# Covariance attention: where the last image's projections stand among its expands

### What is the reference?

```python
# x: (16, 256, 128, 128) f32, seen as 16 images of C=256 channels and m=16384 pixels; IC=32
g_x = einsum('ic,bcm->bim', g_w, xf) + g_b
t   = einsum('ic,bcm->bim', theta_w, xf) + theta_b
mu  = mean(t, axis=-1)
sigma = (einsum('bim,bjm->bij', t, t) / m - mu[:, :, None] * mu[:, None, :]) / sqrt(ic)
attn  = softmax(sigma, axis=-1)
y   = einsum('bij,bjm->bim', attn, g_x)
out = einsum('ci,bim->bcm', w_w, y) + w_b + xf
```

### What was edited?

In the last image four tiles' y are made before and around the softmax, not two. Tiles 2 and 3 are put into the two halves of `shift`, and so are tiles 6 and 7 later. Behind the last image's expands, both projections of tile n + 4 stand behind both expands of tile n, where one projection of tile n + 2 stood behind each expand. The order of the other images stays, but for `moments_of(0, 5)`, which comes ahead of `theta(0, 6)` in the first image.

```diff
+    SHIFTED_LAST = LAST_IMAGE - 1, LAST, 1, 1
+        def ahead(image):
+            return 4 if image == LAST_IMAGE else 2
+
+        def y_of(image, n):
+            if n % ahead(image) < 2:
+                return y_sb[:, n % 2, :]
+            return shift[:, bass.ts(n % 2, CHUNK)]
...
# TensorE
-                        mm = pe.matmul(ps_out[:, half, c, :], v_sb[rows, bass.ts(k, P)], y_sb[rows, n % 2, :],
+                        mm = pe.matmul(ps_out[:, half, c, :], v_sb[rows, bass.ts(k, P)], y_of(image, n)[rows, :],
...
-                project(image, 1, 1)
+                project(image, ahead(image) - 1, 1)
...
-            def last_tile(image):
+            def last_tiles(image):
+                moments_of(image, LAST - 2)
+                for n in range(ahead(image) - 2):
+                    for k in range(KB):
+                        project(image, n, k)
+                theta(image, LAST - 1)
                 for k in range(KB):
-                    project(image, 0, k)
+                    project(image, ahead(image) - 2, k)
                 moments_of(image, LAST - 1)
                 theta(image, LAST)
-                project(image, 1, 0)
+                project(image, ahead(image) - 1, 0)
                 moments_of(image, LAST)
                 attention(image)
...
             for n in range(TILES):
                 for k in range(KB):
                     expand(LAST_IMAGE, n, k)
-                    if n + 2 < TILES:
-                        project(LAST_IMAGE, n + 2, k)
+                if n + 4 < TILES:
+                    for k in range(KB):
+                        project(LAST_IMAGE, n + 4, k)
...
# ScalarE
+                if image == LAST_IMAGE and 2 <= n < 4:
+                    act.wait_ge(shift_added, MADE[SHIFTED_LAST])
-                act.activation(y_sb[:, n % 2, :], ps_y[:], ACT.Identity, bias=g_bias[:]).then_inc(y_ready, 1)
+                act.activation(y_of(image, n), ps_y[:], ACT.Identity, bias=g_bias[:]).then_inc(y_ready, 1)
...
-                copy_y(image, 1)
+                copy_y(image, ahead(image) - 1)
-            def last_tile(image):
-                copy_y(image, 0)
+            def last_tiles(image):
+                for n in range(ahead(image) - 2):
+                    copy_y(image, n)
+                copy_t(image, LAST - 1)
+                copy_y(image, ahead(image) - 2)
                 copy_t(image, LAST)
                 attention(image)
...
             for n in range(TILES):
                 copies_wy(LAST_IMAGE, n)
-                if n + 2 < TILES:
-                    copy_y(LAST_IMAGE, n + 2)
+                if n + 4 < TILES:
+                    copy_y(LAST_IMAGE, n + 4)
```

More of the change, by code:

```diff
@@ L307, in both_phases @@
                         theta(image + 1, n - LAG)
[L308 to L311, removed]
+                last_tiles(image + 1)
             pe.wait_ge(weights_loaded, 2 * 16)
             pe.wait_ge(constants_ready, 2)
-            for n in range(LAST):
+            for n in range(LAST - 1):
                 theta(0, n)
@@ L318, in _ @@
                     moments_of(0, n - 1)
-            last_tile(0)
+            last_tiles(0)
             for image in range(LAST_IMAGE):
@@ L381, in both_phases @@
                         copy_t(image + 1, n - LAG)
-                for n in range(TILES - LAG, LAST):
-                    copy_t(image + 1, n)
-                last_tile(image + 1)
+                last_tiles(image + 1)
             act.dma_start(weights_sb[:], weights).then_inc(weights_loaded, 16)
```

### Where does the old version spend its time?

The page is one execution under the profiler, slowest core; times in us unless marked ns, Lnnn a source line. Parts: engine busy times, 40 slices in busy tenths (PEclk is TensorE's granted clock), DMA queues, the critical chain, the costliest instruction groups (busy, mean ns, idle before and its releaser), DMA issues.

```text
span 1288.0 us, 17448 instructions
## 1 busy us (share of the span) xinstructions
PE 1048.5 (81%) x7392; PEld 358.4 (28%) x7392; DVE 575.9 (45%) x605; ACT 332.1 (26%) x456; POOL 450.2 (35%) x381
## 2 busy tenths in 40 slices
PE   5898978879688796877969779698796977969775
PEld 1332323323222232222323223222232222322221
DVE  1363635526264362543626436254362643626434
ACT  1232322213122231222313223122131322313233
POOL 0152533415244151442514415144151442514337
PEclk9999999979999898999989989889898988989988
DMA  9999999999999999999999999999999999999969
GB/s 392 421 417 425 426 426 427 426 427 425 426 426 426 426 426 426 426 426 416 423 426 424 427 403 426 426 409 426 416 422 425 421 425 416 415 426 420 425 283 392
DMA packets 73997, 538.14 MB, mean 418 GB/s; under 512 B 8224, under 2 KB 8384, under 8 KB 8384
## 3 DMA queue, kind: packets, MB, share of 16 engines
q1 hardware_dynamic: 39168, 285.23, 53.1%
q0 software_dynamic: 34560, 251.67, 46.5%
q10 hardware_dynamic: 192, 0.13, 0.0%
HBM read 268.57 MB, written 268.44 MB: 417 GB/s over the span
## 4 chain that ended last, share of the span: by engine, by line
DMA 49%; PE 35%; DVE 7%; ACT 3%; POOL 3%; issue 2%; SPq 1%; DVEq 0%; POOLq 0%
DMA out_dram<-ring 34%; DMA ring<-in_x_dram 15%; PE ps_out L272 14%; PE ps_y L253 11%; PE ps_t L236 5%; DVE ring L416 5%; PE ps_s L243 4%; POOL ring L202 3%; ACT shift L352 1%; PE ps_s L285 1%; SPq L172 1%; DVE tT L408 1%; ACT t_sb L335 1%; PE ps_s L279 1%; ACT t_sb L364 1%
## 5 line engine op out<-in xcount | busy, mean ns | idle before, releaser
L416 DVE SCALAR_TENSOR_TENSOR ring<-ps_out,weights_sb,ring 128x1024 f32<-128x1024 f32 x378 | 471.0, 1273 | 198.4 <-PE ps_out L272 197.2
L272 PE MATMUL ps_out<-y_sb,v_sb 32*128 32x512 f32 x2048 | 360.3, 649 | 49.1 <-DVE ring L416 38.5
L236 PE MATMUL ps_t<-ring,weights_sb 128*32 128x512 f32 x2048 | 270.4, 634 | 119.1 <-DMA ring<-in_x_dram 111.3
L208 POOL DMA_DIRECT2D out_dram<-ring x240 | 132.9, 554 | 628.8 <-DVE ring L416 566.4
L202 POOL TENSOR_TENSOR ring<-ring,shift 128x1024 f32<-128x1024 f32 x120 | 282.7, 2355 | 167.6 <-ACT shift L352 167.6
L408 DVE STREAM_TRANSPOSE tT<-t_sb 128x512 f32<-128x512 f32 x128 | 91.2, 713 | 456.6 <-ACT t_sb L335 430.3
L253 PE MATMUL ps_y<-ring,weights_sb 128*32 128x512 f32 x2048 | 284.1, 668 | 0.0
L352 ACT ACTIVATE shift<-ps_out,weights_sb 128x1024 f32<-128x1024 f32 x120 | 133.8, 1115 | 527.9 <-PE ps_out L272 527.9
L243 PE MATMUL ps_s<-tT 128*128 128x129 f32 x1024 | 155.1, 296 | 41.8 <-DVE tT L408 41.6
L272 PEld LDWEIGHTS ps_out<-y_sb,v_sb 32*128 32x128 f32 x2048 | 107.3, 186 | 248.7 <-issue 104.7
L243 PEld LDWEIGHTS ps_s<-tT 128*128 128x128 f32 x1024 | 130.3, 199 | 164.1 <-DVE tT L408 107.3
(11 more groups left out here) (25 smaller groups left out, 51.0 us busy)
## 6 DMA issues: line engine op xcount, KB each, us to landing
ring<-in_x_dram SPq DMA_DIRECT2D x256, 1024.0 KB, 11.3
out_dram<-ring POOLq DMA_DIRECT2D x240, 1024.0 KB, 32.3
out_dram<-ring SPq DMA_DIRECT2D x16, 1024.0 KB, 5.1
weights_sb<-in_weights_dram ACTq DMA_DIRECT2D x1, 98.0 KB, 5.2
w_sb<-in_w_wT_dram ACTq DMA_DIRECT2D x1, 32.0 KB, 5.7
```

The lines of the kernel that those rows point to most:

```text
L208: pool.dma_start(out_blocks[image, :, k, bass.ts(n, TILE)], ring[:, s]).then_inc(stored[s], 16)
L236: mm = pe.matmul(ps_t[q * IC:(q + 1) * IC, :], theta_sb[:, k, :], chunk(image, n, k, q), start=(k == 0), stop=(k == KB - 1))
L272: mm = pe.matmul(ps_out[:, half, c, :], v_sb[rows, bass.ts(k, P)], y_sb[rows, n % 2, :], start=True, stop=True)
L416: dve.scalar_tensor_tensor(out=x_of, in0=ps_out[:, half, :, :], scalar=w_bias[:, k:k + 1], in1=x_of, op0=ALU.add, op1=ALU.add).then_inc(ou ...
```

### How fast was the old version?

| | before |
|---|---|
| median of three runs | 1293.44 us (1290.04 to 1295.39) |
| profiled execution | 1289.75 us, span 1288.0 us, granted clock 0.94 |
| PE, DVE, ACT, POOL busy | 81%, 45%, 26%, 35% |
| DMA | 538.14 MB, mean 418 GB/s |
| stretch 1160 to 1230 us | 418 to 431 GB/s |
| stretch 1235 to 1240 us | 31 GB/s |
| stretch 1250 to 1270 us | 415 to 419 GB/s |
| last load lands, last add ends | 1229.7 us, 1281.3 us |

### Faster or slower?

The edit cost 0.60% of the run time.

| | before | after |
|---|---|---|
| median | 1291.89 us (8 runs, 1288.58 to 1298.00) | 1299.92 us (8 runs, 1297.43 to 1304.14) |
| profiled execution | 1289.75 us, span 1288.0 | 1299.47 us, span 1297.7 |
| first expand starts | 1238.41 | 1238.33 |
| tile 0: first expand to first expand of tile 1 | 6.33 | 9.34 |
| tiles 1 to 3, each | 5.11 | 5.44 |

The ratio is 1.0060 (95% interval 1.0035 to 1.0084): slower by 8 us. In the two profiled executions the first expand starts at the same time (1238.41 and 1238.33), so their difference lies in the last 60 us: 8.7 us in the loop and 1.1 behind it. So what an edit costs is read from the loop first, and the medians carry the spread of the part ahead.

The account below looks back on a forecast made before the run. DMA was taken to set the pace up to 1234 us, then a loop of expand on TensorE and add on VectorE; 1293.4 + 2.6 - 0.4 + 2.0 = 1297.6 us, predicted as 1297.5 us, range 1292.5 to 1302.

Parts of the forecast that it names:

- A loop of expand and add sets the end, the stores follow it.: Last image after the softmax: expand and add alternate, two units take 5.11 us; the last store leaves after the last add.
- the four early projections: Ahead of the last image's expands: they fall into load waits and cost nothing.
- Taking the projection from between the two expands shortens nothing; two in a row cost 0.66 us a tile for tiles 0 to 3, 2.6 us.: Tiles 0 to 3: the second expand still waits for the add; two projections take 2.13 us, 2.6 us more in all.
- At tile 0 0.4 us comes back, since the second expand no longer waits for a slow projection.: Tile 0 of the last image: about 0.4 us saved, the second expand being free of a slow projection.
- The low clock comes from about 1270 us and costs two to four more expands, unless it recovers, 2 us.: Tiles 4 to 7, without projections: two to four more expands slow by 0.95 us each, an estimate of 2 us.
- The strongest way out named: Around the softmax: denser work keeps full clock through 1239 to 1243, second expand starts loop 2 us sooner; about 1293 us.

### Why the prediction's direction and range held and its parts were off

The main cause of the 8.0 us is TensorE's clock in the last 20 us. With four tiles' y ready ahead, the last projections end at 1264 us in place of 1270, after that only expands are left, and from 1268 us on the granted clock is 0.50 (the 1.2 GHz level) to the end. Six expands take 2.09 us in place of 1.14, where the kernel before had one such: five more, 4.7 us, and each lies on the chain expand, add, expand. With four extra matmuls, whose output is not used, put behind each expand of tiles 4 to 7 of the changed kernel, the clock stayed at 1.00, all these expands took 1.14 us, and the stretch from the first expand to the start of the last two adds (the loop) shrank from 50.3 to 44.4 us (median 1296.3 us). With these matmuls and one projection behind each expand, as in the kernel before, the changed kernel took 1293.1 us; with that order and without them 1298.2, still with six slow expands. Two projections in a row put alone into the kernel before cost 3.2 us (1295.1 and 1291.8) and brought no slow expand at the end. It is not a matter of one execution: the mean granted clock over all runs was 0.938 before, 0.934 after the change, 0.931 with four tiles ahead in alternation, and 0.941 to 0.942 with the extra matmuls behind the expands of tiles 4 to 7.

The forecast was 1297.5 us (1292.5 to 1302.0), the kernel took 1299.92; it moved as forecast, and by twice as much (8.0 us, not 4.1). The forecast started from a median of three runs, 1293.4, that eight runs put at 1291.9, so its time came out nearer than its change. The outcome, slower by 0.60%, was the one given a chance of 0.30; within 0.5% had 0.67. Point by point:

- *A loop of expand and add sets the end, the stores follow it.* Right. The first expand starts at the same time in both traces, so the four early projections cost nothing there, as was forecast, and the loop's 41.6 and 50.3 us differ by 8.7, most of the 9.7 us between the two profiled executions. But in the kernel before the stores are barely ahead: a tile's 2.1 MB take an estimated 5.0 us at the 418 GB/s measured, and the loop takes 5.11, so a faster loop would gain little.
- *Taking the projection from between the two expands shortens nothing; two in a row cost 0.66 us a tile for tiles 0 to 3, 2.6 us.* The mechanism is right, the size was twice too large for tiles 1 to 3: 5.44 us a tile and not 5.11, 0.33 each, 1.0 us. The sum took two projections as 2 x 1.06 us; queued back to back they take 1.85 in the chain. With this order alone put into the kernel before, five tiles took 5.44 us each.
- *At tile 0 0.4 us comes back, since the second expand no longer waits for a slow projection.* This step failed: with the 0.66 us it makes 0.3 us for tile 0, which took 3.0 us more (9.34 and 6.33). The second expand did start 0.4 us sooner (2.50 us after the first, and 2.88 before), but its second half still had to wait for VectorE's second add, which ended 3.6 us after the first expand's start in both kernels. What was left out is the low clock under the rest of the tile, put at nothing: the forecast took the clock of that stretch as given. The clock fell in both kernels within 2.5 us of the start of the first expand, but it was back at 1243.1 in the kernel before and only at 1247.5 here, 6.8 us after it fell, so that the second expand (3.27 us) and both projections (3.57 us) all ran at the low clock, and in the queue they stand ahead of tile 1. With the order alone changed, tile 0 took 8.7 us. With extra matmuls in the gap behind the first expand as well as behind those of tiles 4 to 7, it took 6.7, the clock not falling at all in that execution; so all but 0.3 of the 3.0 us went with the low clock. Why the clock came back late is open: the 1.36 us gap behind the first expand may play a part, but with one projection behind each expand and the extra matmuls of tiles 4 to 7 the clock was low for 6.8 us too, and tile 0 took 7.5.
- *The low clock comes from about 1270 us and costs two to four more expands, unless it recovers, 2 us.* The mechanism is right and was the main one; the term was mis-sized. It came at 1268 and never went back: five more expands, 4.7 us.

The parts are +3.0, +1.0 and +4.7, less 0.1 at tile 4, and make the 8.7 but for rounding; of the forecast's +2.6, -0.4 and +2.0 none was close. That the time still fell into the range is partly luck: tile 0 was 2.7 us over its part of the sum (0.3) and the end clock 2.7 over its 2.0, tiles 1 to 3 were 1.0 under their 2.0, the starting value was 1.5 too high, and the range reached 4.4 us above the sum. The strongest way out named, a full clock from 1239 to 1243 by denser work ahead of the softmax, did not come: after the change the clock fell at 1240.7, where it had fallen at 1239.7.

The Trainium skill (TensorE: Matmul & The Clock Gate, Part 1: The HAM clock gate) calls the throttled state the default, released by activity, with two levels, 1.2 and 2.4 GHz. The trace agrees: both levels are seen, and it was added work on TensorE that held the higher one. The same page (HAM oscillation) tells of a kernel that falls to the low clock at each wait for a transfer. Here the waits ahead of the fall were short ones for the add, about 1.4 us each, with an expand of 1.14 us between them.

Behind the loop, from the start of the last two adds to the end of the span, the profiled executions took 7.1 to 9.3 us. Part of it follows the last expand. Where it took 1.14 us (four executions) the flow of the stores ended 6.9 us after that start, with 2.9 MB moved; where it took 2.09 (three), 5.9 to 6.0 us after it, with 2.1 to 2.5 MB. So of the 0.95 us that a slow last expand takes from the loop, the stores seem to give back most; no run changed that expand alone. The rest, 1.1 to 3.2 us in which at most single packets land, stays unexplained; it makes up the 1.1 us behind the loop by which the changed kernel was longer (3.2 and 2.0 us). With one projection behind each expand and the extra matmuls, the changed kernel is still 1.2 us over the one before by the medians, or 0.21% by the ratio (0.03% to 0.39%), with loops equal within 0.2 us; in the profiled executions 1.0 us of stores behind the loop and 0.3 of those last packets answer to it.

### What carries over to other kernels?

Work that hides under another engine's time on the critical loop may still be worth something where it stands: it can hold TensorE's clock up. Before moving such work earlier, look at what TensorE has left in the stretch it is taken from, and count what every matmul there costs at the low level if the clock falls and stays. Two small pieces that each hide under a 1.28 us add do not hide when they stand together.

### What did the runs show of the hardware?

- The clock stayed at the low level under a steady loop: for 20 us TensorE ran a 2.09 us expand out of each 3.5 us at 0.50, and the clock did not rise. In the kernel before, once its projections were done, the same loop at the full clock ran an expand of 1.14 us out of each 2.55 for 7.4 us before the clock fell, with no wait over 1.5 us.
- From the end of the last projection to the fall of the clock it took 4.0 us after the change, 5.5 with four tiles ahead in alternation, 7.4 in the kernel before, and 9.6 with the order alone, where the fall came behind the last expand and cost nothing. These are single executions, so a count of slow expands from one trace carries that spread with it.
- Two projections queued back to back take 1.92 us in the timeline at the full clock, one alone 1.06.
- The stores landed sooner where the loop was slower: their median time from issue to landing was 5.1 us before, 4.3 us after the change, 4.5 with four tiles ahead in alternation, 4.1 with the order alone, and 5.2 to 5.4 with the extra matmuls behind the expands of tiles 4 to 7.
